# Last stage of a two-block sequence kernel: spread norm work on ScalarE, later squares on GpSimd, an earlier final down burst

## The edit

ScalarE's norm work is laid one feature block a step, after steps 11, 12, 13 and 14, in place of two after 11 and two after 12. GpSimd begins the squares when the outputs of tile t - 2 are evacuated (`s_xo`), in place of when the transposed factors of tile t - 1 are there (`s_bf`). In tile 7, which makes no norm, the final down burst goes after step 14, ahead of the sixteenth up block, and VectorE evacuates the output of tile 6 in step 15, ahead of that step's product, in place of in the last pass. The last pass issues its four bursts directly, which leaves their order as it was.

```diff
@@ pe_C
                 if prev and j % BURST == 1:
                     down_burst(pe, t - 1, j - 1 - BURST)
-
+                if prev and j == last_burst:
+                    down_burst(pe, t - 1, JT - BURST)
+
+            last_burst = JT - 1 if norm else JT - 2
+            if not cur:
+                for j0 in range(0, JT, BURST):
+                    down_burst(pe, t - 1, j0)
+                return
             for j in range(2, JT):
...
                 step(j, j % 2)
-            if prev:
-                down_burst(pe, t - 1, JT - BURST)
@@ act_C
-                if norm:
-                    norm_act(act_, T + 1, 1 - par, j - C_NORM + 10, t + 1, C_G, ZERO)
+                if norm and j == C_NORM + 2:
+                    norm_copy(act_, T + 1, N_BANK)
+                if norm and C_NORM + 3 <= j < C_NORM + 3 + KT:
+                    norm_mod(act_, T + 1, t + 1, C_G, ZERO, j - C_NORM - 3)
+                    norm_hi(act_, T + 1, 1 - par, j - C_NORM - 3)
@@ dve_C
             if not cur:
-                for m in range(KT):
-                    output(t - 2, m)
                 dve.wait_ge(s_bs, t)
...
                 if end:
                     if norm:
                         split_up_lo(dve, s + j + 1, 0, 1 - p, rawC)
+                    else:
+                        for m in range(KT):
+                            output(t - 1, m)
@@ gpsimd
                 for par in (0, 1):
-                    pool.wait_ge(s_bf, 2 * i + (1 + par))
+                    pool.wait_ge(s_xo, KT * (2 * i + (B + par)))
                     pool_norm(pool, 2 * i + (2 * B + 2 + par), par)
```

## The program it belongs to

```python
scale = cond @ norm_w.T + 1.0
ms = jnp.mean(x * x, axis=-1, keepdims=True)
h = x * (scale[:, None, :] * jax.lax.rsqrt(ms + EPS))
u = h @ up_w.T                                   # 512 -> 2 * 2048
val, gate = jnp.split(u, 2, axis=-1)
h = val * jax.nn.gelu(gate, approximate=False)
hq = act_quant(h)      # per position: 127 / max|h|, rounded
wq = weight_quant(down_w)
y = hq @ wq.T                                    # 2048 -> 512
return y + x
```

## Where the time went without the edit

| what | value |
|---|---|
| time of the profiled execution | 2848.21 us |
| its span | 2846.4 us |
| PE busy | 2778.0 us (98%) |
| DVE busy | 1632.0 us (57%) |
| ACT busy | 1392.4 us (49%) |
| POOL busy | 532.8 us (19%) |
| chain that ended last, share of PE | 90% |
| PE busy in 2388 to 2496 us (one tile of stage C) | 104.65 of 108.0 us |
| PE busy in 2712 to 2813 us (tile 7, which has no norm) | 101.00 of 101.0 us |
| PE busy in 2813 to 2846 us (the last pass) | 17.36 of 33.0 us |

### Its profile

The page is one execution under the profiler, slowest core; times in us unless marked ns, Lnnn a source line. Parts: engine busy times, 40 slices in busy tenths (PEclk is TensorE's granted clock), DMA queues, the critical chain, the costliest instruction groups (busy, mean ns, idle before and its releaser), DMA issues.

```text
span 2846.4 us, 42197 instructions
## 1 busy us (share of the span) xinstructions
PE 2778.0 (98%) x14906; PEld 2205.7 (77%) x14906; DVE 1632.0 (57%) x2447; ACT 1392.4 (49%) x2624; POOL 532.8 (19%) x642
## 2 busy tenths in 40 slices
PE   7999999999999999999999999999999999999997
PEld 6777777777776888888888888888777777777775
DVE  4866866866867444434344444444666566566566
ACT  4866866866867343434344343434434434433431
POOL 2211211211211030302111120303213213213200
PEclk9999999999999999999999999999999999999999
DMA  5323323323334210101010100131200100100001
GB/s 173 83 76 103 91 75 96 99 76 82 101 86 160 92 53 0 52 0 52 0 52 0 52 15 37 43 119 55 72 1 15 45 30 15 45 31 15 30 30 45
DMA packets 51778, 163.48 MB, mean 57 GB/s; under 512 B 8608, under 2 KB 8608, under 8 KB 41888
## 3 DMA queue, kind: packets, MB, share of 16 engines
q1 hardware_dynamic: 51616, 161.26, 18.3%
HBM read 85.73 MB, written 25.17 MB: 39 GB/s over the span
## 4 chain that ended last, share of the span: by engine, by line
PE 90%; DVE 4%; ACT 3%; issue 2%; DMA 0%; POOL 0%; ACTq 0%; DVEq 0%; POOLq 0%
PE bank L716 46%; PE bank L742 12%; PE bank L428 7%; PE bank L350 5%; PE bank L459 4%; PE bank L881 4%; PE bank L405 4%; PE bank L365 3%; PE bank L509 3%; ACT P L421 1%; PE bank L254 1%; DVE up L710 1%; PE bank L469 0%; PE bank L1192 0%; ACT xn L301 0%
## 5 line engine op out<-in xcount | busy, mean ns | idle before, releaser
L716 PE MATMUL bank<-h,up 128*128 128x512 f32 x6144 | 1436.5, 391 | 21.1 <-DVE up L710 13.1
L716 PEld LDWEIGHTS bank<-h,up 128*128 128x128 f32 x6144 | 1149.8, 188 | 267.6 <-issue 24.3
L421 ACT ACTIVATE P<-bank,negmax 128x512 f32<-128x512 f32 x512 | 352.7, 691 | 108.3 <-DVE negmax L410 101.9
L410 DVE TENSOR_REDUCE negmax<-bank 128x1 f32<-128x512 f32 x512 | 340.6, 681 | 83.5 <-PE bank L405 83.5
L733 ACT ACTIVATE act<-bank 128x512 f32<-128x512 f32 x256 | 152.8, 597 | 479.2 <-PE bank L716 338.9
L742 PE MATMUL bank<-hidden,dn 128*128 128x512 f32 x1536 | 367.9, 389 | 0.0
L772 DVE TENSOR_TENSOR prod<-bank,act 128x512 f32<-128x512 f32 x128 | 88.5, 691 | 473.0 <-PE bank L716 473.0
L742 PEld LDWEIGHTS bank<-hidden,dn 128*128 128x128 f32 x1536 | 288.2, 188 | 60.3 <-issue 0.4
L428 PE MATMUL bank<-ident,P 128*128 128x128 f32 x2048 | 309.7, 274 | 10.8 <-ACT ss L293 5.6
L428 PEld LDWEIGHTS bank<-ident,P 128*128 128x128 f32 x2048 | 249.9, 141 | 80.7 <-issue 13.6
L278 POOL TENSOR_TENSOR nrm<-nrm 128x4 f32<-128x4 f32 x72 | 22.6, 314 | 1317.6 <-DVE nrm L268 1313.9
(11 more groups left out here) (107 smaller groups left out, 2775.8 us busy)
## 6 DMA issues: line engine op xcount, KB each, us to landing
QK<-stage SPq DMA_DIRECT2D x384, 128.0 KB, 2.4
xn<-x SPq DMA_DIRECT2D x24, 1024.0 KB, 4.9
xr<-x SPq DMA_DIRECT2D x24, 1024.0 KB, 4.8
x<-xr SPq DMA_DIRECT2D x16, 1024.0 KB, 3.9
rawB<-wB SPq DMA_DIRECT2D x16, 768.0 KB, 5.9
rawC<-wC SPq DMA_DIRECT2D x16, 512.0 KB, 3.5
out<-xr SPq DMA_DIRECT2D x7, 1024.0 KB, 4.4
rawD<-wD SPq DMA_DIRECT2D x8, 512.0 KB, 5.7
```

The source lines that it names most:

```text
L410: dve.reduce_max(negmax[:, n:n + 1], bank[S_BANK[n % 3]][:, :], AX.X, negate=True).then_inc(s_nm, 1)
L421: act_.activation(P[:, n % 4], bank[S_BANK[n % 3]][:, :], ACT.Exp, bias=negmax[:, n:n + 1], accum_out=sums[:, n // UN % 2, c:c + 1]).then_ ...
L716: mm = pe.matmul(bank[to][:, :], up[:, p, a, D * half + 128 * kt:D * half + 128 * kt + 128], h[:, par, c, kt], start=(k == 0), stop=(k == 11))
```

## Forecast, written ahead of the run

TensorE was taken to bound stage C, its idle time there being what can be won: 11 + 7.5 + 2.2 = 20.7 us off 2849 gives 2828.3, stated as 2829 us, range 2824 to 2838.

## Measured

Run time went down by 0.57%.

The changed kernel takes 2833.18 us, the median of four runs (2832.72 to 2833.72), beside 2849.16 us before in the same comparison: a ratio of 0.9943, with a 95% interval of 0.9931 to 0.9956. It is 16.0 us faster, where 20 us were forecast.

The account below looks back on a forecast made before the run.

Parts of the forecast that it names:

- The thirteenth block's split: Stage C, seven norm tiles: TensorE's 13.1 us wait for VectorE's low part falls to about 0.3 a tile, 11 us won.
- The start of tiles 2 to 6: TensorE's 5.7 and 2.3 us lost there: squares moved around the first down burst, which hides VectorE's slowing; 7.5 us won.
- The end: Four outputs leave the critical path; transposes 2.7 us later, scaling begins near 2818.8 in place of 2820.98; 2.2 us won.
- the blocks moved to later steps: Stage C: norm blocks moved later stand mostly before a down burst, which hides them; no cost was put in the sum.
- the strongest way to a slower kernel: Stage C: four norm steps slip 1 us each, squares' 3 us unhidden; about 2872 us; slower by over 0.2%: chance 0.03.

## Afterwards

### Why the prediction was right in its direction and 4 us off

The main cause of the gain is that TensorE no longer stands idle for late work of VectorE in the last stage: these waits, 21.1 us before (seven waits ahead of the thirteenth weight block, ten at the start of tiles 2 to 6), are 4.6 us after. A tile of that stage (tile 5 to tile 6) took 104.55 us in place of 107.94. The main reason why the gain was 16.0 us and not 20 is a stop that the forecast had not seen. TensorE's program has tiles 1 to 6 as a loop of two tiles a pass, and the load of the next `xn` (1 MB) now lies over its instruction fetch at the loop's two jumps back, where it stops for 2.82 and 2.69 us. With the load alone moved behind that fetch, the changed kernel took 2825.96 us in place of 2833.18. Beside 2849 us before, the spread of ScalarE's norm work alone took 2847.18 us, as it brings the same two stops; the later squares alone took 2842.51, and the early last burst and output alone 2846.39.

Point by point, in us of the two profiled executions, which lie 14.7 us apart where the medians lie 16.0 apart:

- **The thirteenth block's split.** Forecast: one norm block a step takes away the pair of ScalarE operations ahead of the split, leaves about 0.3 us a tile, and wins 11 us. The wait fell from 1.75 to 0.52 us in each of six tiles, 7.4 us. In tile 0 it fell from 2.53 to 1.46 us, and the tile became 2.58 us shorter, since more than the wait went: before, the clock granted in 2044 to 2050 us was 0.77, part of it at the lower level of 1.2 GHz after that idle time, and now it is 1.00. Together that is 10.0 us, and 9.8 with 0.2 us lost elsewhere in tile 1. The residue was set too low (0.3 us, measured 0.52), because the split that GpSimd's making of a low part overlaps still takes 2.05 us (2141.59 to 2143.64) and not 1.2, and TensorE was done at 2143.22.
- **The start of tiles 2 to 6.** Forecast: 7.5 us, by moving the squares to where a down burst hides the slowing of VectorE. It was more, about 2.1 us in each of five tiles, 10.8 us. A tile without a jump won 3.4 us, of which 1.2 are the split's. Two idle pieces of 0.46 and 1.15 us were taken away, and each piece cost about a quarter of a microsecond more than the profile counts as idle. From 2288.27 to the matmul that ends the first piece, at 2299.88, passed 11.61 us, where the same 48 matmuls take 10.99 in the changed kernel, so the piece of 0.46 cost 0.62: the profile draws each matmul 0.39 us long, though one starts every 0.227, and the last one's drawn end runs into the gap. The first step behind the gap is longer too, 0.335 us.
- **The end.** Forecast: transposes 2.7 us later, scaling 2.2 us earlier. That was right: from the transposes of tile 7 to the first of the last 64 matmuls passed 106.73 us, 2.3 us less than the 109.03 before. But 1 us was given back behind it. The 64 matmuls take 16.37 us in place of 15.34, because up to 2811 us they run at a granted clock of 0.50 (1.2 GHz), after TensorE had been mostly idle since 2800.0. Before, they came after 6.31 us of idle time; the window 2822.7 to 2825.0 had 0.50, and the next, to 2827.0, had 0.87 already. Windows of the last pass after (width; busy us of PE, PEld, DVE, ACT and POOL; granted clock; DMA share and GB/s):

```profile
2800.00:2802.40 2.40, 0.04 (x1) 0.00 (x0) 1.68 (x3) 0.63 (x1) 0.00 (x0) 1.00 0.52 218
2802.40:2805.00 2.60, 1.16 (x9) 0.93 (x10) 1.24 (x5) 0.00 (x0) 0.00 (x0) 1.00 0.50 202
2805.00:2806.90 1.90, 0.99 (x6) 0.59 (x4) 1.72 (x4) 0.60 (x1) 0.00 (x0) 0.50 0.71 207
2806.90:2809.00 2.10, 2.05 (x5) 0.73 (x6) 2.10 (x5) 0.00 (x0) 0.00 (x0) 0.50 0.74 312
2809.00:2811.00 2.00, 2.00 (x6) 0.73 (x5) 2.00 (x5) 0.00 (x0) 0.00 (x0) 0.50 0.00 0
2811.00:2813.00 2.00, 2.00 (x8) 0.78 (x7) 2.00 (x6) 0.00 (x0) 0.00 (x0) 0.79 0.00 0
```

  With this part alone the kernel was 2.7 us faster, with an interval from 0 to 5.4; its profiled execution had 0.50 from 2816 to 2826 us as well and won only 0.5 us. How much the median run gives back is open.
- **The sum.** Without the stops at the jumps the places sum to 21.8 us in the traces (2.6 in tile 0, 1.0 in tile 1, 3.4 in each of tiles 2 to 6, 1.3 at the end), as against 20.7 forecast. That these two lie so close is partly luck: the start of the tiles was forecast 3.3 us too low, the split 1.2 and the end 0.9 us too high. The stops took 7.0 us back, a term that the sum didn't have; the result lies in the stated range because that range left 9 us on this side.
- **The step that failed.** The prediction said that "the blocks moved to later steps stand mostly before a down burst, which hides them", and put their cost at nothing. For the weight splits that held: none behind the thirteenth is waited for. But the last of these blocks also releases the load of `xn`, which so moved from well ahead of the last burst to within a microsecond of it. At the two jumps of TensorE's loop the instruction packet then begins 3.6 and 3.4 us after the start of that burst in place of 0.7, and TensorE stops for 2.82 and 2.69 us. The first stop also drops the clock (granted 0.64 in 2274.6 to 2279.4), so that 12 matmuls take 4.37 us in place of 3.0; behind the second they take 2.98. Against the kernel with the later load, tiles 2 to 4 together cost 7.0 us more in the trace, and the whole kernel 7.2 us more in the times. The reverse was shown as well: the kernel before, with its load held back and nothing else, stopped at the same jumps for 2.04 and 1.68 us and took 4.2 us more. So it is shown by runs that the load's place makes the stops; that it does so through the instruction packet rests on the order of time in the traces, which was the same at every jump.

What the prediction gave as the strongest way to a slower kernel, four norm steps that each slip by a microsecond, did not come: only for the split of the thirteenth block does TensorE still wait.

### What to carry to other kernels

When work is moved later, follow what its last piece releases, buffers and transfers too, and look at what stands where those now start; a load that nobody is waiting for can still cost time by standing in front of an instruction fetch at a loop's jump. Idle time that the profile puts down to "issue" and that stands only at every second tile points to the program's own loop: look there for packets of the kind "instruction". And a gap opened in TensorE's work near the end can be paid for twice, by the gap and by the lower clock behind it.

### What the runs showed of the hardware

- TensorE went on past the jump 2.8 to 3.4 us after the start of an instruction packet, at all 14 jumps of the seven kernels with a trace. Where the packet began within the first 1.2 us of a down burst of 3.5 us, the burst hid this but for 0.43 us or less. Where a 1 MB load, about 3.5 us on the DMA engines, came first, TensorE stopped for 1.68 to 2.82 us.
- In the three kernels where load and fetch met (the changed one, the spread of ScalarE's work alone, the load held back), the instruction packet began only as the load ended or in its last half microsecond, though that queue had 144 packets, over 16 engines, between which it could have stood. At the first jump it was 2.9 us later than undisturbed in the changed kernel and 2.2 in the one with the load held back. What holds it back isn't shown.
- GpSimd's full-width operations slow some of VectorE's: the same split took 1.22 us alone and 2.05 to 2.30 us under squares or low parts. The product, one of whose inputs is TensorE's output bank, took the same 0.69 us under a GpSimd sum (at 2291.37 us before) as alone.
